# A mixture-of-experts layer on one core: the short sixth tile set in two halves of the array, and three experts kept out of the adding scatters

## The edit

*The sixth tile.* The 512 tokens of the 42-column tile are split into two sides of 256 (groups 0 and 2, groups 1 and 3). Side 0 goes to columns 0 to 41 of the array and partitions 0 to 41 of PSUM, side 1 to columns and partitions from 64; ACT applies Silu to each side. In the down sums the groups are taken in pairs: five full matmuls for each group of the pair, then the two short ones, one on rows 0 to 42, one on rows 64 to 106, each into its own bank. The 43 rows of W_down are loaded twice. All experts use banks 4, 5, 2 and 3, so the turn waits for the reads of the expert before, and the second pair for ACT's copies.

*Search rounds.* The guess of a round comes in front of a pair's sums and its count behind the pair.

*The end stage.* LATE becomes 5: the blocks are loaded and expert 5's rows gathered after the adds of expert 4. Expert 5 is treated as expert 6 was, expert 6 likewise in a round of its own with an output buffer and a semaphore, and expert 7 as before. SP loads the up weights of experts 6 and 7 between the fourth and fifth block; expert 6's down weights before all stores and expert 7's after them. ACT norms one block before the activations of expert 6, two rows after each of its first five activations, and all others before those of expert 7. DVE centres each pair of expert 7 on its own.

```diff
-LATE = E - GS
-NORMS = NT + GS * KT
+LATES = 3
+LATE = E - LATES
+NORMS = NT + LATES * KT
...
-            return (4, 5, 2, 3)[j] if e >= LATE else 4 + j % 2
+            return (4, 5, 2, 3)[j]
...
-                sp.dma_start(wdn_s[0:FR + 1, FT - 1, :], wdn[e, full:F + 1, :]).then_inc(s_wdn, 16)
+                for side in range(2):
+                    sp.dma_start(wdn_s[side * SIDE:side * SIDE + FR + 1, FT - 1, :], wdn[e, full:F + 1, :]).then_inc(s_wdn, 16)
...
-            for e in range(1, E - 1):
+            for e in range(1, LATE + 1):
...
-            for b in range(2):
-                sp.wait_ge(s_fin, TB * (b + 1))
-                store_block(b)
-            sp.wait_ge(s_dmm, KT * (E - 1))
-            load_down(E - 1)
-            for b in range(2, NB - 2):
+            sp.wait_ge(s_ybfree, LATE + 2)
+            for b in range(NB // 2):
+                load_rows(b)
+            sp.wait_ge(s_umm, FT * (LATE + 1))
+            load_up((LATE + 1) // GS)
+            for b in range(NB // 2, NB):
+                load_rows(b)
+            sp.wait_ge(s_dmm, KT * (LATE + 1))
+            load_down(LATE + 1)
+            for b in range(NB - 2):
                 sp.wait_ge(s_fin, TB * (b + 1))
                 store_block(b)
             for b in range(NB - 2, NB):
                 sp.wait_ge(s_fin_last, TB * (b - NB + 3))
                 store_block(b)
-            sp.wait_ge(s_late, 16 * GS * KT)
+            sp.wait_ge(s_dmm, KT * (E - 1))
+            load_down(E - 1)
+            sp.wait_ge(s_late, 16 * LATES * KT)
...
                     for c in range(C):
-                        mm = pe.matmul(ps[0:width, f % 2, :], wup_s[:, c, f * P:f * P + width], xgt[:, c, :],
-                                       start=(c == 0), stop=(c == C - 1))
+                        if f < FT - 1:
+                            mm = pe.matmul(ps[:, f % 2, :], wup_s[:, c, f * P:(f + 1) * P], xgt[:, c, :],
+                                           start=(c == 0), stop=(c == C - 1))
+                        else:
+                            for side in range(2):
+                                at = side * SIDE
+                                mm = pe.matmul(ps[at:at + FR, f % 2, 0:HALVES].rearrange("p (a k) -> p a k", a=2),
+                                               wup_s[:, c, f * P:F],
+                                               xgt[:, c, :].rearrange("p (a b k) -> p b a k", a=2, b=2)[:, side],
+                                               start=(c == 0), stop=(c == C - 1), tile_position=(0, at))
...
+                    if e:
+
+                        pe.wait_ge(s_y, e * KT + 2)
                     turn(e + 1)
...
+                pe.wait_ge(s_wdn, 48 * e + 48)
+                for pair in range(KT // 2):
+                    for j in (2 * pair, 2 * pair + 1):
+                        if e:
+
+                            pe.wait_ge(s_y, (e - 1) * KT + (j + 3))
+                        if pair and not last:
+
+                            pe.wait_ge(s_xt, C * (e + 2))
+                        for f in range(FT - 1):
+                            if j == 0:
+                                pe.wait_ge(s_mid, e * FT + (f + 3))
+                            pe.matmul(ps[:, down_bank(e, j), 0:D], mid[:, f, j * P:(j + 1) * P], wdn_s[:, f, :],
+                                      start=(f == 0), stop=False)
+                    if pair == 0:
+                        pe.wait_ge(s_mid, e * FT + (FT + 2))
+                    for side in range(2):
+                        at = slice(side * SIDE, side * SIDE + FR + 1)
+                        pe.matmul(ps[:, down_bank(e, 2 * pair + side), 0:D], mid[at, FT - 1, pair * P:(pair + 1) * P], wdn_s[at, FT - 1, :],
+                                  start=False, stop=True, tile_position=(side * SIDE, 0)).then_inc(s_dmm, 1)
+                    if e < 2:
+                        count_second(4 + 4 * e + pair)
+                    if e == 2 and pair == 0:
...
-                    if e < 2 and j % 2:
+                    if e < 2 and j % 2 == 0:
                         guess(4 + 4 * e + j // 2)
...
-            for b in range(3):
-                block_moments(b)
+            spread(E - 1)
+            numbers(E - 1)
+            gates(LATE + 1)
...
             for j in range(KT):
                 late_sum(LATE, j, yb)
-                if j % 2 == 0:
-                    block_moments(3 + j // 2)
-            for b in range(5, NB):
+                block_moments(j)
+            for b in range(KT, NB):
                 block_moments(b)
...
+            gates(E - 1)
             dve.wait_ge(s_ylate, 2 * 16 * KT)
+            for j in range(KT):
+                late_sum(LATE + 1, j, y_sixth)
+            dve.wait_ge(s_y, KT * (LATE + 2) + 2)
+            moments(NT + KT, lambda t: y_sixth[:, t, :], KT)
+            for j in range(KT):
+                centred(NT + KT + j, o_late[1][:, j, :], y_sixth[:, j, :], s_fin_sixth)
+
+            dve.wait_ge(s_ylate, 3 * 16 * KT)
             for pair in range(KT // 2):
                 for j in (2 * pair, 2 * pair + 1):
                     late_sum(E - 1, j, y_last)
                 dve.wait_ge(s_y, KT * (E - 1) + 2 + 2 * pair + 2)
-                moments(NT + KT + 2 * pair, lambda t: y_last[:, 2 * pair + t, :], 2)
-            for j in range(KT):
-                centred(NT + KT + j, o_late[:, 1, j, :], y_last[:, j, :], s_fin_seventh)
+                moments(NT + 2 * KT + 2 * pair, lambda t: y_last[:, 2 * pair + t, :], 2)
+                for j in (2 * pair, 2 * pair + 1):
+                    centred(NT + 2 * KT + j, o_late[2][:, j, :], y_last[:, j, :], s_fin_seventh)
...
+                if f < FT - 1:
+                    act.activation(mid[:, f, :], ps[:, f % 2, :], ACT.Silu, bias=bup_s[:, e // GS, f:f + 1]).then_inc(s_mid, 1)
+                else:
+                    for side in range(2):
+                        at = slice(side * SIDE, side * SIDE + FR)
+                        last = act.activation(mid[at, f, 0:HALVES], ps[at, f % 2, 0:HALVES], ACT.Silu, bias=bup_s[at, e // GS, f:f + 1])
+                    last.then_inc(s_mid, 1)
...
-            for tile in range(3 * TB):
+            for tile in range(TB):
                 normed_row(tile)
 
+            for f in range(FT - 1):
+                up(LATE + 1, f)
+                for tile in range(TB + 2 * f, TB + 2 * f + 2):
+                    normed_row(tile)
+            up(LATE + 1, FT - 1)
+            turn(E - 1)
+            for tile in range(TB + 2 * (FT - 1), NT - 2 * TB):
+                normed_row(tile)
+            for j in range(KT):
+                normed(NT + j, o_late[0][:, j, :], yb[:, j, :])
             for f in range(FT):
                 up(E - 1, f)
-                normed_row(3 * TB + f)
...
             pool.wait_ge(s_ybfree, LATE + 2)
             late_rows(0)
+            gather(E - 1)
             for b in range(4):
                 factors(b * TB, TB)
...
+            into(LATE, yb)
             factors(4 * TB, 2 * TB)
+            pool.wait_ge(s_into, 16 * KT)
+            late_rows(1)
             factors(6 * TB, 2 * TB, False)
             factors(NT, KT)
...
+            into(LATE + 1, y_sixth)
             pool.wait_ge(s_out, 16 * NB)
             for j in range(KT):
...
+                late_out(LATE, j, s_fin)
+            factors(NT + KT, KT, False)
+            pool.wait_ge(s_into, 2 * 16 * KT)
+            late_rows(2)
             pool.wait_ge(s_late, 16 * KT)
             for j in range(KT):
-                pool.wait_ge(s_fin_seventh, j + 1)
-                pool.indirect_dma_start(out=out[:, :], out_offset=bass.IndirectOffsetOnAxis(ap=idx[:, E - 1, j:j + 1], axis=0),
-                                        in_=o_late[:, 1, j, :], in_offset=None).then_inc(s_late, 16)
+                late_out(LATE + 1, j, s_fin_sixth)
+            for pair in range(KT // 2):
+                factors(NT + 2 * KT + 2 * pair, 2, False)
+                if pair == 0:
+                    pool.wait_ge(s_late, 2 * 16 * KT)
+                for j in (2 * pair, 2 * pair + 1):
+                    late_out(E - 1, j, s_fin_seventh)
```

More of the change, by code:

```diff
@@ L52 @@
 FR = F - (FT - 1) * P
+SIDE = P // 2
 KSEL = N // E
@@ L566, in _, with load_rows @@
                 load_down(e)
-            sp.wait_ge(s_ybfree, LATE + 2)
-            for b in range(NB):
+            def load_rows(b):
                 tiles = slice(b * TB, (b + 1) * TB)
@@ L1380, in up @@
             def up(e, f):
-                width = P if f < FT - 1 else FR
                 act.wait_ge(s_umm, FT * e + (f + 1))
-                act.activation(mid[0:width, f, :], ps[0:width, f % 2, :], ACT.Silu,
-                               bias=bup_s[0:width, e // GS, f:f + 1]).then_inc(s_mid, 1)
+                if f < FT - 1:
[5 more added lines that the diff above has]
+                    last.then_inc(s_mid, 1)
             def expert(e):
@@ L1404, in _ @@
             expert(LATE)
-            for tile in range(3 * TB):
```

(18 more changed lines are left out.)

44 lines of the change are left out of this document (7 added, 37 removed).

## What the kernel has to compute

```
logits = xf @ Wr + br;  Sm = softmax(logits)           # 4096 x 8
G, idx = top_k(Sm.T, 512)                              # each of 8 experts takes 512 tokens
mid = silu(tokens @ W_up[group] + b_up)                # 256 -> 682; two experts share a W_up
out = mid @ W_down + b_down                            # 682 -> 256
y = zeros.at[idx].add(G * out)                         # a token may be taken by several experts
x = layernorm(x + y)
```

## The kernel as it stood

| | |
|---|---|
| median of 3 runs | 435.29 us (434.12 to 436.79) |
| the profiled execution | 434.87 us |
| its span, first to last instruction | 433.1 us |
| PE busy (matmuls) | 368.4 us, 85% |
| DVE, ACT, POOL busy | 55%, 34%, 38% of the span |
| mean granted PE clock | 0.928 |
| chain that ended last, by engine | PE 61%, DVE 12%, POOL 11%, DMA 5%, issue 5% |

### Its profile

One profiled execution on the slowest core, in us unless ns is written; L12 is line 12 of the kernel. 1 busy time (PEld: TensorE's weight loads), 2 busy tenths in 40 slices (PEclk: granted clock), 3 DMA queues, 4 the chain that ended last, 5 costly groups with the idle time before them and its releaser, 6 DMA issues.

```text
span 433.1 us, 5640 instructions
## 1 busy us (share of the span) xinstructions
PE 368.4 (85%) x1651; PEld 244.4 (56%) x1651; DVE 236.6 (55%) x885; ACT 147.7 (34%) x350; POOL 164.8 (38%) x250
## 2 busy tenths in 40 slices
PE   8899999899997980114899999999999999999920
PEld 7788886467775650003447565573856657374610
DVE  0775554787889888878663745513130301059450
ACT  2333323344686884330031220403112030346600
POOL 0310053001567884001703542336344243564853
PEclk9999999999999996555699999999999999999985
DMA  8935444500133554900301452416343262699641
GB/s 252 353 105 190 149 147 145 178 0 2 51 123 116 178 176 143 10 0 2 92 9 51 89 117 81 57 50 113 116 89 51 70 131 53 113 297 375 215 150 48
DMA packets 50046, 50.75 MB, mean 117 GB/s; under 512 B 12169, under 2 KB 43234, under 8 KB 50018
## 3 DMA queue, kind: packets, MB, share of 16 engines
q1 hardware_dynamic: 44066, 40.32, 31.5%
q0 software_dynamic: 5952, 10.10, 11.7%
HBM read 32.97 MB, written 17.43 MB: 116 GB/s over the span
## 4 chain that ended last, share of the span: by engine, by line
PE 61%; DVE 12%; POOL 11%; DMA 5%; issue 5%; SPq 3%; ACT 2%; POOLq 0%; DVEq 0%; ACTq 0%
PE ps L829 16%; PE ps L798 15%; PE ps L633 6%; PE ps L625 6%; PE ps L609 5%; PE ps L770 3%; PE ps L706 3%; POOL rstd L1435 3%; DMA heads<-ysum,idx 2%; DVE qexp L1054 2%; PE ps L719 2%; PE ps L785 1%; DMA heads<-xt 1%; POOL ysum L1488 1%; POOL xg L1481 1%
## 5 line engine op out<-in xcount | busy, mean ns | idle before, releaser
L829 PE MATMUL ps<-wdn_s,ht_all 128*128 128x256 f32 (+1 forms) x384 | 95.4, 394 | 0.0
L798 PE MATMUL ps<-xgt,wup_s 128*128 128x512 f32 (+1 forms) x192 | 87.5, 608 | 0.1
L829 PEld LDWEIGHTS ps<-wdn_s,ht_all 128*128 128x128 f32 (+1 forms) x384 | 67.8, 189 | 24.9 <-issue 18.4
L1383 ACT ACTIVATE ht_all<-ps,bup_s 128x512 f32<-128x512 f32 (+1 forms) x48 | 33.0, 687 | 122.1 <-PE ps L798 122.1
L1481 POOL DMA_INDIRECT xg<-table,idx x32 | 32.3, 1010 | 89.2 <-DVE idx L1181 46.4
L798 PEld LDWEIGHTS ps<-xgt,wup_s 128*128 128x128 f32 (+1 forms) x192 | 33.2, 182 | 47.6 <-issue 47.6
L1488 POOL DMA_INDIRECT ysum<-yb,idx x24 | 40.6, 1693 | 46.6 <-DVE yb L1213 41.1
L1213 DVE TENSOR_SCALAR yb<-ps,gate 128x256 f32<-128x256 f32 x24 | 11.6, 484 | 55.7 <-PE ps L829 55.7
L609 PE MATMUL ps<-wqkv_s,heads 128*128 128x264 f32 x128 | 33.3, 410 | 1.8 <-DMA heads<-xt 1.8
L719 PE MATMUL ps<-wp_s,turned 128*128 128x264 f32 x128 | 33.7, 385 | 0.0
L625 PE MATMUL ps<-h_all,heads 128*128 128x258 f32 (+1 forms) x128 | 30.4, 382 | 0.0
(11 more groups left out here) (193 smaller groups left out, 533.7 us busy)
## 6 DMA issues: line engine op xcount, KB each, us to landing
wdn_s<-wdn SPq DMA_DIRECT2D x8, 640.0 KB
h_all<-x SPq DMA_DIRECT2D x8, 512.0 KB, 5.6
ht_all<-xtq SPq DMA_DIRECT2D x8, 512.0 KB, 3.6
table<-x SPq DMA_DIRECT2D x32, 128.0 KB, 1.7
ysum<-x SPq DMA_DIRECT2D x32, 128.0 KB, 1.8
h_all<-ysum SPq DMA_DIRECT2D x8, 512.0 KB, 8.7
out<-h_all SPq DMA_DIRECT2D x8, 512.0 KB, 5.6
heads<-xt SPq DMA_DIRECT2D x7, 512.0 KB, 4.1
```

The costliest lines, as they stand in the source:

```text
L798: mm = pe.matmul(ps[0:width, f % 2, :], wup_s[:, c, f * P:f * P + width], xgt[:, c, :], start=(c == 0), stop=(c == C - 1))
L829: mm = pe.matmul(ps[:, bank, 0:D], mid[0:rows_, f, j * P:(j + 1) * P], wdn_s[0:rows_, f, :], start=(f == 0), stop=(f == FT - 1))
L1383: act.activation(mid[0:width, f, :], ps[0:width, f % 2, :], ACT.Silu, bias=bup_s[0:width, e // GS, f:f + 1]).then_inc(s_mid, 1)
```

## Measured

The kernel now needs 3.0% less time.

The changed kernel took 422.13 us (median of four runs, 421.53 to 425.22), the kernel before 435.22 (four runs) on the same chip: a ratio of 0.9701 with a 95% interval of [0.9671, 0.9731], 13 us faster. The profiled execution took 421.53 with a span of 419.5 and a mean granted clock of 0.917.

A forecast was written before the change was run, and what follows sets the result against it. PE bounds the kernel before up to 414.40; afterwards POOL's queue bounds the end. T is the end of expert 4's down sums. Tile 9.45 plus tail 2.1, 11.6 off 434.87, gave 423.3, stated as 423.5; range 417 to 431.

The forecast's parts named there:

- rival (b): Sixth tile: both sides overlap fully, 2.54 us gained per expert, 420.1 us in all; chance 0.11.
- the tail: From expert 4's last down sum to the end: 87.9 us instead of 90.0, so 2.1 shorter.
- PE's first stall: Expert 6's up products, after two tiles: PE waits 1.8 us for ACT's first rows and first activation.
- The gain per expert: Divided sixth tile, up and down: between 0.82 and 2.54 us, middle 1.89 taken, over five experts 9.45.
- starts are in order: A1, A2 with B1 beside it, B2: Sixth tile: product halves start in order; one of four hidden in down sums (pair 5.34 us), up tile five steps (1.07).
- The term for the visits: Down sums: one entry into the short rows per pair instead of two, 0.41 us each, 0.82 per expert.
- (a): Sixth tile: sides run one after the other, only visits saved, 0.82 us per expert, 428.7 us; chance 0.16.
- (c): Sixth tile: column halves gain nothing and lose hidden loads, row halves overlap; 0.31 us per expert, 431.2 us; chance 0.08.
- (d): Sixth tile: every hop between sides drains 0.41 us, 1.23 lost per expert, slower at 439.0 us; chance 0.07.
- Rival (e): End stage: every landing slow and the gather behind 1.24 MB, some 6 us longer, 429 us; chance 0.11.
- 6 us of room: Expert 7's down sums: late down weights leave PE's sums 6 us before POOL asks for them.
- The search rounds: Experts 0 and 1, guess ahead of a pair: no cost; if slack is misread, up to 0.5 us in each.

The follow-up runs named there:

- the second one: Second profiled execution, from running the changed kernel unaltered again beside the kernel with only the up weights early; that rerun measured 422.1 us, ratio 0.9696 to the kernel before.
- after: The changed kernel itself, with the whole change against the kernel before: 422.13 us, ratio 0.9701.

## Review

### Why the prediction was right, and where it was wrong

The forecast was 423.5, the result 422.1. Two terms of the sum were off, in opposite directions, so that the number came so near is in part luck: in the tile it was rival (b), with a chance of 0.11, that came true, and the tail was longer. By its own signs the forecast held in the chain after expert 4, which has no PE and lasts 88 to 89; the pair (5.16 for 5.34), the sixth up tile (0.85 shorter, not 0.64), the start of expert 5 and PE's first stall were not as it said.

**The gain per expert** was put at 1.89 and measured 2.51, almost rival (b)'s 2.54. The step that failed is "starts are in order: A1, A2 with B1 beside it, B2", with one hidden product in the down sums and five steps in the up tile. Here the two halves of an f32 product on one side did not hold back the other side: two of four short products are hidden (0.70 against 1.13), and eight column products hold PE for 0.99 where four whole ones held it 1.84. The term for the visits was right: 0.82 predicted, 0.74 to 0.82 measured. Over five experts the error is 12.57 - 9.45 = 3.1 us too little gain. The rule of the Trainium skill, TensorEngine Tiling (Array Packing), Key Properties, whose second half no row showed then, is borne out by these runs: entering the short rows still costs the 0.33 stop, going from side to side costs none, and the sides run beside each other. Rivals (a), (c) and (d) fall with it; for (c), the eight column loads came in 0.59 in all, less than eight times 0.117 in the open, although the two column sides share all rows. By the rule that (c) rested on, the Trainium skill, TensorE: Matmul & The Clock Gate, Part 3, they should not overlap; the trace disagrees here as it did before.

**The tail** was put at 87.9 and is 89.1 in the profiled execution and 88.1 in the second one. Step by step, predicted and measured after T: adds landed 11.4 and 11.3; first late sum 22.1 and 22.0; write-back of expert 5 33.5 and 34.0; gather of expert 6's rows 40.9 and 41.4; centred 50.1 and 50.6; write-back of expert 6 51.5 and 52.6 (51.6 in the second); output of expert 5 56.8 and 57.8; gather of expert 7's rows 63.1 and 63.8; last issue 80.4 and 81.0; end 87.9 and 89.1. The steps were right. That the bound passes to POOL's queue is borne out by after's chain, which has no PE behind expert 4, and by the kernel without expert 5's scatters; the stores, which the prediction had in a tie with it (56.1 to 56.9), landed at T + 54.6, 3.2 before they were wanted. One landing (6.57 instead of about 4) and 0.6 at the very end are what the sum lacked. Rival (e) named such landings, but put them at 6 us. Expert 5 begins 12.69 sooner, 3.2 more than 9.45 (0.1 of it lies ahead of expert 0). With both errors the sum comes to 423.3 - 3.2 + 1.2 = 421.3; the time around the span is 0.3 longer than before, and the profiled execution took 421.53.

**What bounded the kernel before** was read wrongly in one sentence: "So PE sets the pace up to 414.40". On the chain before PE ends with expert 5's sums, at 368.49, and behind it the last sums waited for expert 7's rows, which landed at 415.15 (410.29 + 4.86). The sum did not use this sentence. The tile alone shows it: with PE 2.5 us per expert faster, the stretch from expert 6 to the end grew.

What the tail is worth as a gain was read too high: 2.1 was forecast as against 90.0, and the end stage by itself showed no difference. Its saving is 0.9 to 1.9 us of the tail in the profiles; by the runs with the end stage alone it lies between a gain of 1.1 us and a loss of 0.2.

**The stalls of PE** were named at the wrong cause. Forecast was 1.8 behind ACT's first rows; the profile shows 2.81 ahead of the stage instead. Its releaser is not named, but the up weights were issued (SP's timeline) and landed (issues, with KB and us to landing) so that PE could begin at 356.1:

```profile
345.64 0.51 SPq L531 DMA_DIRECT2D wup_s<-wup  x1
...
wup_s<-wup SPq DMA_DIRECT2D x1, 682.0 KB, 10.4
```

They were issued at T + 15.3, as said, but landed 10.4 later, where "near 23" allowed some 7.5. The gathers, the block loads and they shared about 350 GB/s then; issued ahead of the block loads they landed in 4.7. With the weights early the forecast stall appears where it was put, 2.41 behind ACT, and PE ends at T + 69.0, as forecast. "6 us of room" for expert 7's weights was all but used up: PE's first pair was done at 400.2, expert 7's rows landed at 400.95. It cost nothing since POOL had the longer line, by 0.7, and that two wrong stalls did no harm to the sum is luck too.

**The search rounds** at nothing was right for the order chosen, and dear for the other one: the guess in front of the pair is worth 15.7 us to the changed kernel.

### What to carry to other kernels

Price a product too short for the array twice, with the visit (its stops) and with its streaming, since pairing saves the first and placing the pair on two sides of the array the second; here the visits gave a third of the gain, and each of the two placings another. When the work before a serial end stage is made shorter, follow the queue that issues that stage, count its issues, and look for the transfers it waits for at its last writes: moving weights forward for an idle matrix engine only delayed the stores that the queue waited for.

### What was not expected of the hardware

The granted clock. The views are busy time by windows (the window, its length, then PE, PEld, DVE, ACT, POOL with counts, PEclk, DMA share, GB/s): after in its wait of 2.81 and behind it, after behind its wait of 3.41, and the same place in its second profile, there with the timeline's line.

```profile
354.00:356.00 2.00, 0.00 (x0) 0.00 (x0) 1.89 (x11) 0.00 (x0) 1.05 (x1) 1.00 1.10 358
...
358.00:360.00 2.00, 2.00 (x4) 0.77 (x3) 1.89 (x11) 1.13 (x3) 0.89 (x3) 0.50 1.09 357
...
394.00:396.00 2.00, 2.00 (x6) 1.55 (x6) 1.41 (x4) 0.00 (x0) 1.52 (x2) 0.50 0.00 0
```

```profile
392.24 4.58 PE L843 MATMUL ps<-wdn_s,ht_all 128*128 128x256 f32 x20 [3.45 <-DMA wdn_s<-wdn]
...
394.00:396.00 2.00, 2.00 (x11) 1.76 (x10) 0.03 (x1) 0.00 (x0) 1.45 (x2) 1.00 0.28 78
```

After a wait of 3.4 us the clock fell to 0.50 (1.2 of 2.4 GHz) in one execution and stayed at 1.00 in the other, where the wait was 3.45: the length of a wait alone does not settle it. Of the four waits of 2.64 to 2.71 in the kernel with the rounds behind, two had a fall behind them and two had none. And in the kernel with the short rows on one side, it fell to 0.50 with PE busy throughout:

```profile
286.00:288.00 2.00, 2.00 (x13) 1.72 (x13) 0.33 (x2) 0.00 (x0) 0.42 (x1) 0.81 0.00 0
288.00:290.00 2.00, 2.00 (x6) 1.64 (x5) 0.00 (x0) 0.00 (x0) 1.57 (x2) 0.50 0.27 68
```

The stretch before it was the making of a token list, 32 products of 8 columns in 2.04; the sums behind it took 6.25 instead of 4.58. What decides in each case stays open. One price recurs, 1.7 us for one fall (10.52 - 8.85 in expert 6, 6.25 - 4.56 twice above, 7.11 for twelve up products that elsewhere in the same kernel took 5.42), but it is not the only one: behind the wait of 3.41 it was 2.7 (7.26 - 4.58), and behind the wait of 3.50 in the kernel with the tile alone 3.0 (7.54 - 4.58).
